# Narrower waits for X slots, earlier OR weight slices and a reordered last NOT half in a DLRM tower

**Trace summary.** The page is one execution under the profiler, slowest core; times in us unless marked ns, Lnnn a source line. Parts: engine busy times, 40 slices in busy tenths (PEclk is TensorE's granted clock), DMA queues, the critical chain, the costliest instruction groups (busy, mean ns, idle before and its releaser), DMA issues.

```text
span 2235.1 us, 26257 instructions
## 1 busy us (share of the span) xinstructions
PE 2104.3 (94%) x9264; PEld 941.8 (42%) x9264; DVE 1018.5 (46%) x1298; ACT 541.1 (24%) x637; POOL 611.7 (27%) x585
## 2 busy tenths in 40 slices
PE   7999999999999986997999799989979999999999
PEld 3444434444444432443444344434434444344443
DVE  8656646646656634564346345534541211212112
ACT  1653312313313311221222122122212112111121
POOL 0013322223233323553443444344321110101001
PEclk9999999999999998998999899989989999999999
DMA  7447677687597788773676476466749531625314
GB/s 322 106 158 227 204 225 213 195 266 204 190 276 214 205 223 261 151 154 87 121 138 122 110 135 129 78 135 129 130 169 228 104 94 40 113 64 103 94 28 94
DMA packets 413621, 348.60 MB, mean 156 GB/s; under 512 B 358816, under 2 KB 359072, under 8 KB 405492
## 3 DMA queue, kind: packets, MB, share of 16 engines
q1 hardware_dynamic: 332020, 168.74, 34.6%
q0 software_dynamic: 76032, 155.34, 24.1%
q10 hardware_dynamic: 5504, 23.63, 2.7%
HBM read 339.05 MB, written 50.42 MB: 174 GB/s over the span
## 4 chain that ended last, share of the span: by engine, by line
PE 63%; DMA 17%; DVE 9%; issue 8%; ACT 1%; POOL 1%; DVEq 0%; POOLq 0%; SPq 0%; ACTq 0%
PE mm L577 56%; DMA side<-in_table,stage 10%; DMA rows<-in_table,stage 5%; PE mm L587 5%; DVE piece L1066 3%; DVE part_max L1066 2%; PE tl L719 1%; DVE few L1066 1%; PE tl L713 1%; DMA Wt<-t_rows,stage 1%; DVE X L1229 1%; DMA X<-in_pair_w 0%; DVE Wt L1200 0%; DMA X<-in_w2ta 0%; DVE Hb L1182 0%
## 5 line engine op out<-in xcount | busy, mean ns | idle before, releaser
L577 PE MATMUL mm<-X,W 128*128 128x512 f16 x6144 | 1341.4, 381 | 93.9 <-issue 40.6
L577 PEld LDWEIGHTS mm<-X,W 128*128 128x128 f16 x6144 | 602.7, 98 | 832.7 <-issue 102.2
L577 PE MATMUL mm<-W,Hb 128*128 128x512 f16 x1536 | 337.7, 382 | 12.2 <-ACT acc L842 8.8
L404 POOL DMA_INDIRECT rows<-in_table,stage x160 | 175.4, 1096 | 547.3 <-DVE X L1146 141.2
L1182 DVE TENSOR_TENSOR Hb<-tmp,Hb 128x512 f16<-128x512 f32 x128 | 88.3, 690 | 445.2 <-ACT tmp L912 340.9
L577 PEld LDWEIGHTS mm<-W,Hb 128*128 128x128 f16 x1536 | 150.6, 98 | 198.0 <-ACT acc L842 10.4
L404 POOL DMA_INDIRECT side<-in_table,stage x128 | 141.4, 1105 | 202.7 <-DVE piece L1066 172.6
L577 PE MATMUL mm<-Hb,Fw 128*128 128x512 f16 x768 | 169.2, 379 | 0.5 <-DVE Hb L1363 0.5
L1200 DVE SCALAR_TENSOR_TENSOR Wt<-side,few,Wt 128x1024 f32<-128x1024 f32 x80 | 102.8, 1285 | 76.9 <-DMA side<-in_table,stage 68.6
L1066 DVE TENSOR_REDUCE piece<-side 128x1 f32<-128x1024 f32 x56 | 68.2, 1218 | 150.2 <-DMA side<-in_table,stage 149.9
L842 ACT ACTIVATE acc<-mm 128x512 f32<-128x512 f32 x64 | 38.2, 597 | 387.6 <-DVE mm L1270 387.6
(11 more groups left out here) (182 smaller groups left out, 1355.6 us busy)
## 6 DMA issues: line engine op xcount, KB each, us to landing
X<-in_pair_w SPq DMA_DIRECT2D x16, 1024.0 KB, 9.9
pair_split<-X SPq DMA_DIRECT2D x16, 1024.0 KB
t_rows<-acc ACTq DMA_DIRECT2D x32, 512.0 KB
W<-pair_split SPq DMA_DIRECT2D x16, 1024.0 KB, 17.4
W<-in_wn SPq DMA_DIRECT2D x2, 4096.0 KB, 18.1
rem_split<-rows SPq DMA_DIRECT2D x12, 512.0 KB
X<-in_w2ta SPq DMA_DIRECT2D x8, 512.0 KB, 10.2
X<-in_w2to SPq DMA_DIRECT2D x8, 512.0 KB, 3.3
```

The source lines that it names most:

```text
L404: return pool.indirect_dma_start(dst, None, source, bass.IndirectOffsetOnAxis(ap=index, axis=0), bounds_check=bound, oob_is_err=False)
L577: last = pe.matmul(bank, a(pa), b(pb), start=(n == 0), stop=(n == 3 * len(pairs) - 1))
```

**Old kernel.**

| what | us |
|---|---|
| median of 3 runs | 2261.21 |
| profiled execution, its own time | 2236.9 |
| its span | 2235.1 |
| PE busy (x9264 matmuls) | 2104.3 (94%) |
| DVE busy | 1018.5 (46%) |
| POOL busy | 611.7 (27%) |
| ACT busy | 541.1 (24%) |
| granted TensorE clock, mean | 0.976 |
| PE idle ahead of the first AND block | 23.75 |
| PE idle ahead of AND blocks 2, 3 and 4 | 12.43, 13.33, 13.09 |
| PE idle ahead of the first OR block | 16.72 |

**Computes.**

```python
t = tanh(relu(x_not @ Wn1 + bn1) @ Wn2 + bn2)        # fields 2 and 3, 1024 -> 1024 -> 1024
iv = field_vectors.at[:, not_idx, :].set(t)
# pair_fuse: v = concat(left, right), 2048 wide
and_out = relu(v_and @ Wa1 + ba1) @ Wa2 + ba2        # pairs (0,1) and (2,3)
or_out = relu(v_or @ Wo1 + bo1) @ Wo2 + bo2          # pair (4,5)
z = (and_out.sum(1) + or_out.sum(1) + einsum('bfh,f->bh', iv, remaining)) / count
h = relu(concat([z, dense_ctx]) @ W_top1 + b_top1)
h = relu(h @ W_top2 + b_top2)
y = h @ W_top3
```

**Change tried.** Three things change. The two semaphores `emptied` become one pair for tiles of the own block (soon_turned), one pair for tiles of the next block (next_turned) and one for each remainder store (rem_stored), and TensorE waits for those of the tiles it reads. The last AND block is written out of the loop, and the OR slice of group m - 1 is loaded once that group is done, between the turns of the block; before, the eight slices followed all turns. In the last NOT half the store of job 2 and the load of job 3 move ahead of the last turn, job 3 is read, scaled and split two groups later, and GpSimd issues two looks between the gathers of fresh rows.

```diff
--- before.py
+++ after.py
@@ -59,13 +59,32 @@
 R0_OR = R0_AND + BLOCKS * R_AND
 
 TURNED_NOT = 16 * (R0_AND // RT)
-EMPTIED_AND = 16 * (1 + BLOCKS * R_AND // 2)
 TURNED_OR = 16 * (1 + BLOCKS * R_OR // RT)
 
 AND_ORDER = ([("pair", n) for n in range(7)] + [("rest", 0)] + [("pair", n) for n in range(7, 12)] + [("rest", 1)]
              + [("pair", n) for n in range(12, TILES_AND)] + [("rest", 2), ("rest", 3)])
 PAIR_AT = {n: r for r, (kind, n) in enumerate(AND_ORDER) if kind == "pair"}
 REST_AT = {t: r for r, (kind, t) in enumerate(AND_ORDER) if kind == "rest"}
+SOON = 2 * RT
+
+
+def same_use(r):
+    kind, n = AND_ORDER[r]
+    return [p for p, (k, v) in enumerate(AND_ORDER) if k == kind and
+            (p % 2 == r % 2 and (v < SOON) == (n < SOON) if kind == "pair" else v == n)]
+
+
+def uses(r):
+    return 16 * len(same_use(r))
+
+
+def uses_to(r):
+    kind, n = AND_ORDER[r]
+    token = (n >= SOON) if kind == "pair" else (n >= 2)
+    return 16 * (same_use(r).index(r) + 1 + token)
+
+
+NEXT_LAST = [max(PAIR_AT[n] for n in range(SOON, TILES_AND) if PAIR_AT[n] % 2 == q) for q in range(2)]
 SPLITS_AT = [(0, 1), (2,), (3,), (4,), (5,), (6, 7), (8,), (),
              (9, 10), (11,), (12, 13), (14,), (15,), (16,), (17,), (18,)]
 
@@ -249,7 +268,14 @@
         pair_step = sem("pair_step")
         high, taken = sem("high"), sem("taken")
         turned_not = [sem(f"turned_not{t}") for t in range(RT)]
-        emptied = [sem(f"emptied{s}") for s in range(2)]
+        soon_turned = [sem(f"soon_turned{q}") for q in range(2)]
+        next_turned = [sem(f"next_turned{q}") for q in range(2)]
+        rem_stored = [sem(f"rem_stored{t}") for t in range(RT)]
+
+        def emptied_by(r):
+            kind, n = AND_ORDER[r]
+            return (soon_turned if n < SOON else next_turned)[r % 2] if kind == "pair" else rem_stored[n]
+
         turned_or = [sem(f"turned_or{s}") for s in range(RT)]
         tl_full, tl_freed = sem("tl_full"), sem("tl_freed")
         h1_ready = sem("h1_ready")
@@ -288,7 +314,7 @@
                     sp.dma_start(W[:, KT * 2 * H:2 * KT * 2 * H].bitcast(fp32), wn2).then_inc(wn2_in, 16)
                     sp.dma_start(bnb, bn2.partition_broadcast(P)).then_inc(bn2_in, 16)
 
-                    for q, s in enumerate(t_stored + [and_out, y_out, job_stored] + emptied + turned_or):
+                    for q, s in enumerate(t_stored + [and_out, y_out, job_stored] + next_turned + turned_or + rem_stored[2:]):
                         sp.dma_start(token[q:q + 1, :], consts[0:1, :]).then_inc(s, 16)
             sp.wait_ge(rem_ready, 17)
             for t in range(RT):
@@ -338,14 +364,15 @@
             job_load(last, 2)
             for t in range(RT - 1):
                 turn_next(last, 1, t)
+            job_store(last, 2)
+            job_load(last, 3)
+            turn_next(last, 1, RT - 1)
             sp.wait_ge(job_stored, 16 * (1 + KT))
             first_slice(0)
-            turn_next(last, 1, RT - 1)
-            first_slice(1)
-            job_store(last, 2)
-            job_load(last, 3)
             for t in range(RT):
                 turn(not_halves[t], turned_not[t], R0_AND - RT + t, 1, t)
+                if t == 1:
+                    first_slice(1)
             for m in range(2, KT // 2):
                 first_slice(m)
             job_store(last, 3)
@@ -353,19 +380,30 @@
                 first_slice(m)
             sp.wait_ge(job_stored, 16 * (1 + PAIR_SLICES))
 
-            with sp.Fori(0, BLOCKS) as i:
-                for r, (kind, n) in enumerate(AND_ORDER):
-                    if kind == "pair":
-                        turn(and_halves[r % 2], emptied[r % 2], R0_AND + r, 2 * (1 - n // (2 * RT)) + n % (2 * RT) // RT,
-                             n % RT, i, R_AND)
-                    else:
-                        sp.wait_ge(taken, i * R_AND + (R0_AND + r + 1))
-                        sp.dma_start(rem_split[bass.ds(i * BLOCK + n * P, P), :], and_halves[r % 2]).then_inc(emptied[r % 2], 16)
-            for m in range(KT):
-                sp.wait_ge(mm_full, G0_AND + (BLOCKS - 1) * G_AND + KT + m + 1)
-                pair_slice(m, KT + m)
-            for q in range(2):
-                sp.wait_ge(emptied[q], EMPTIED_AND)
+            def and_turn(i, r):
+                kind, n = AND_ORDER[r]
+                if kind == "pair":
+                    turn(and_halves[r % 2], emptied_by(r), R0_AND + r, 2 * (1 - n // (2 * RT)) + n % (2 * RT) // RT,
+                         n % RT, i, R_AND)
+                else:
+                    sp.wait_ge(taken, i * R_AND + (R0_AND + r + 1))
+                    sp.dma_start(rem_split[bass.ds(i * BLOCK + n * P, P), :], and_halves[r % 2]).then_inc(emptied_by(r), 16)
+
+            with sp.Fori(0, BLOCKS - 1) as i:
+                for r in range(R_AND):
+                    and_turn(i, r)
+            for pair in range(AND_PAIRS):
+                for m in range(KT):
+                    for r in SPLITS_AT[pair * KT + m]:
+                        and_turn(last, r)
+                    if pair and m:
+                        sp.wait_ge(mm_full, G0_AND + last * G_AND + KT + m)
+                        pair_slice(m - 1, KT + m - 1)
+            sp.wait_ge(mm_full, G0_AND + last * G_AND + 2 * KT)
+            pair_slice(KT - 1, 2 * KT - 1)
+            and_turn(last, R_AND - 1)
+            for r in [max(PAIR_AT[n] for n in range(SOON) if PAIR_AT[n] % 2 == q) for q in range(2)] + NEXT_LAST + sorted(REST_AT.values()):
+                sp.wait_ge(emptied_by(r), (BLOCKS - 1) * uses(r) + uses_to(r))
             sp.wait_ge(taken, R0_OR)
             sp.wait_ge(wt_out, 16)
             sp.dma_start(Wt[:, :], wt_split).then_inc(wt_back, 16)
@@ -481,8 +519,12 @@
                         next_rows(3)
                         for s in range(2):
                             hold(t_stored[s], 16 * (1 + NOTS * RT // 2))
-                        for t in range(RT):
-                            first_fresh(t)
+                        look(7)
+                        first_fresh(0)
+                        first_fresh(1)
+                        look(8)
+                        first_fresh(2)
+                        first_fresh(3)
                     over_partitions(X_JOB + 1, 1, asked + 3 - (1 if last and j == 1 else 0), i, 3 * NOTS)
                     if not (last and j == 1):
                         next_rows(3)
@@ -492,7 +534,7 @@
                         for t in range(RT):
                             first_fresh(t)
                             look(7 + t)
-                    for k in range(7 + (RT if last and j == 0 else 0), SEEN // NOTS):
+                    for k in range(7 + ((RT, 2)[j] if last else 0), SEEN // NOTS):
                         look(k)
 
             with pool.Fori(0, BLOCKS - 1) as i:
@@ -545,7 +587,7 @@
                         add_part(i, p)
 
             used = BLOCKS * TILES_AND // ROWS
-            hold(emptied[1], EMPTIED_AND)
+            hold(emptied_by(R_AND - 1), (BLOCKS - 1) * uses(R_AND - 1) + uses_to(R_AND - 1))
             hold(part_done, 1 + BLOCKS * PARTS_BLOCK)
             with pool.Fori(0, BLOCKS) as i:
                 for s in range(2):
@@ -652,7 +694,7 @@
 
                         for q in range(2):
                             r = max(PAIR_AT[n] for n in range(slot * RT, (slot + 1) * RT) if PAIR_AT[n] % 2 == q)
-                            pe.wait_ge(emptied[q], i * (8 * R_AND) + 16 * (r // 2 + 2))
+                            pe.wait_ge(soon_turned[q], i * uses(r) + uses_to(r))
 
                     def vectors_whole():
                         slot_whole(1)
@@ -661,7 +703,7 @@
                         slot_whole(0)
                     else:
                         for q in range(2):
-                            pe.wait_ge(emptied[q], i * (8 * R_AND) + 16)
+                            pe.wait_ge(next_turned[q], i * uses(NEXT_LAST[q]) + 16)
                     for m in range(KT):
                         g = G0_AND + pair * KT + m
                         pe.wait_ge(slice_in[m], 16)
@@ -677,9 +719,8 @@
                     top_group(g % RING, m, Fs, Hb, None if m else sums_split).then_inc(mm_full, 1)
 
 
-            pe.wait_ge(act_freed, G0_OR)
             for q in range(2):
-                pe.wait_ge(emptied[q], EMPTIED_AND)
+                pe.wait_ge(next_turned[q], (BLOCKS - 1) * uses(NEXT_LAST[q]) + uses_to(NEXT_LAST[q]))
             with pe.Fori(0, BLOCKS) as i:
                 for q in range(RT):
                     pe.wait_ge(turned_or[q], i * 32 + 16)
@@ -687,6 +728,7 @@
                 for m in range(KT):
                     pe.wait_ge(slice_in[m], 32)
                     if m < RING:
+                        pe.wait_ge(act_freed, G0_OR - RING + m + 1)
                         pe.wait_ge(dve_freed, i * (2 * MT1) + (MT1 + m + 1))
                     else:
                         pe.wait_ge(act_freed, i * KT + (G0_OR + m - RING + 1))
@@ -848,7 +890,7 @@
```

(11 more changed lines are left out.)

**After the run.** New time over old: 0.9709, so faster.

| | before | after |
|---|---|---|
| median, us | 2257.88 (4 runs, 2245.11 to 2268.57) | 2180.38 (4 runs, 2172.99 to 2199.93) |
| ratio, 95% interval | | 0.9709 (0.9672 to 0.9746) |
| profiled span, us | 2235.1 | 2178.8 |
| PE busy, us | 2104.3 | 2100.4 |
| first AND product starts at, us | 856.67 | 862.14 |

In the profiled runs the gain lies wholly behind the first AND product: 1378.4 - 1316.7 = 61.7 us. Up to that product the profiled run of after is 5.5 us later than that of before, and it is already late when the half whose order was changed reaches its second layer (791.17 against 783.56 us), behind NOT blocks whose part of the program the change leaves alone.

What follows compares the result with a forecast made beforehand. TensorE was taken to bound the kernel, busy 2104.3 of 2235.1 us, so its idle gaps counted. Gains 37 + 4 + 17.5 + 20 = 78 us, less 4: 2261 - 74 = 2187 us, 8 in 10 between 2168 and 2212.

Steps and rivals of the forecast that it cites:

- OR slices: Start of OR, 16.7 us late: slices issued within the last AND block land in time, 16 us plus 1.5 for slow start.
- AND gaps: Starts of AND blocks 2 to 4: gaps of 12.4, 13.3, 13.1 us shrink to about 0.5 each, 37 us plus 4.
- Stalls inside the blocks: Inside AND blocks: ScalarE drains the first group some 23 us late, pair 1's tile has 3 us to spare; 4 us off.
- Last NOT half: Before AND: weight job loaded some 15 us earlier, takes end near 828 not 849, AND starts near 836 not 856.7; 20 us.
- the 4 us held back: Taken off the 78 us sum for late ScalarE drains and 8 MB of slices beside the last AND block's gathers.
- its three gains: AND block starts 37 + 4 us, OR start 17.5 us, last NOT half 20 us.

**Why the time was within the range, and which step was wrong.**

The main cause of the gain is shown: TensorE no longer waits at the start of an AND block for a store of a remainder tile that its products do not read. With that one wait put back the kernel took 2220.26 us, 0.990 of the kernel before on the same chip, against 0.971 for the changed kernel; the three gaps were 13.38, 13.77 and 12.16 us and ended with that very store, and the part from the first AND product to the end grew by 43.5 us. The second cause is the early OR slices: with them issued behind the turns again the kernel took 2197.98 us, 0.982 of the kernel before, and that part grew by 16.3 us. Together 59.8 of the 61.7 us by which the part shrank.

- **AND gaps: right.** Forecast: 37 us of idle and 4 us of half pace would go, as the products do not read the remainder tile whose store they waited for. Measured: the gaps 12.43, 13.33 and 13.09 us went to nothing, 768 matmuls take 165.92 us in place of 167.26 to 167.92, and the wait put back costs 43.5 us against the 41 forecast. In the changed kernel that store is issued at 1061.16 us, 9.6 us behind the start of the block that used to wait for it. The granted clock was 0.50, 1.2 GHz, for the first 4 us behind a gap in which TensorE had done nothing for 12.2 us, and 1.00, 2.4 GHz, at the same place without it. The Trainium skill (TensorE: Matmul & The Clock Gate, section "Wait — 56ns, not 53.3ns?") gives a matmul of 512 columns 426.7 ns between starts at the low clock and 215.7 ns at the high one; these traces agree, with 10 matmuls in those 4 us and 165.92 us / 768 = 216 ns.
- **OR slices: right.** The weight slices of OR, issued within the last AND block, land in time: 17.5 us forecast, 16.3 us measured.
- **Stalls inside the blocks: too many allowed for.** 4 us were taken off because ScalarE would drain a block's first products some 23 us late, a tile for pair 1 came with only 3 us to spare, and 8 MB of slices would travel with the last block's gathers. (In the rows it read, 856.67 to 881.12 us, that lag is 24.5 us.) The drain was late, at 1073.17 for a block begun at 1051.56 (21.6 us), and TensorE stopped inside AND blocks only once, for 0.24 us. The 4 PSUM banks hold 4 groups of about 10.4 us, 41.5 us in all, which is more than that lag.
- **Last NOT half: wrong, 20 us forecast, next to nothing gained.** The stretch from the half's second layer to the first AND product took 71.0 us against 73.1, a difference within the spread of such profiles. The step that failed: "it lets the four takes end near 828 us instead of 849". It took VectorE's wait of 17.8 us for a late load to be what delays the takes. But the takes stand in VectorE's program behind looks at gathered rows, one or two per step, and VectorE waited up to 7.1 us for the gather of one. With the load on time these waits grew from 19.0 to 27.7 us, and the last take ended at 849.70 us. Counted within the stretch that is 6.9 us sooner, not 21, and 4.8 of the 6.9 us were lost behind it: the forecast kept 7.6 us from the last take to the first AND product, and it took 12.4. Why that part grew is not shown. What delays the takes was shown by moving the four of them ahead of those looks: they then ended at 829.43 us, the gap ahead of AND fell from 29.37 to 4.82 us and the kernel took 2165.89 us (0.966 of the kernel before). In that kernel the later looks are also gathered later, out of the way of the DMA transposes, and how much of the gain is due to that was not parted. An explanation by full DMA engines (95% busy there) did not stand: with the takes ahead they moved 289 GB/s in the first 46 us of the stretch, where they had moved 244; with the data of five DMA transposes halved the stretch stayed at 72.3 us; and with looks of an eighth of the width VectorE waited as long as with full ones, 27.6 us.
- VectorE does its work in program order: in the changed kernel a take whose input was complete at 824.35 us ran only at 833.87, behind two reads that waited for their rows. The Trainium skill (DVE: scalar operands, raw-bit mode, write accounting and state across instructions, section "Flops that outlive an instruction") says that VectorE's queue is a single one and in order. This trace agrees.
- **Why the sum still came out near.** Forecast 2261 - 74 = 2187 us, measured 2180.38. The 20 us that never came were covered by the 4 us held back, by 3 us more than forecast from AND and OR, and by the spread of the runs: the medians are 77.5 us apart, but the interval of the ratio means 57 to 74 us of 2258, and the traces show 61.7 us behind the first AND product. Taken alone that would be about 2196 us. The forecast of the total was near by luck as far as these 20 us go; two of its three gains were sound.

**What to carry to other kernels.**

Where one semaphore counts several kinds of work on a buffer, look at what was counted last at each wait: if the consumer does not read that item, give it a semaphore of its own; here one such wait was worth 14.5 us a block (43.5 us over three), 1.4 to 2.1 of them for the slow clock behind the gap. When a wait of an in-order engine is removed, walk through everything that stands between it and the operation that matters, and ask what each of those waits for; if the next wait is for data that nobody needs soon, move the operation ahead of it. Judge a part of a change by its own stretch of the trace and not by the total, which can be right with a part wrong.

**What the runs showed that was not expected.**

- Gathers of 128 floats a row made VectorE wait as long as gathers of 1024 (27.6 against 27.7 us for the looks of the same window), though they landed a little sooner (medians of 7.1 and 6.5 us from issue against 8.2 and 9.0). A look's gather is issued only when VectorE has read the look two before it, as there are two buffers; in the changed kernel GpSimd stood 7.21 us for such a read at 831.91 us. That this ring, and not the bytes, sets the pace is an argument and was not tested.
- Five DMA transposes into X with half the data did not shorten the way from the last NOT half's second layer to the first AND product (72.3 us, of which 7.0 behind the last take).
- That stretch varied, with the reordered half, from 66.7 to 78.8 us between profiles of kernels whose programs are the same up to there, while the part behind it was steady: 1315.6, 1315.7, 1316.4 and 1316.7 us in the four kernels that have the new waits and early slices and an unchanged order of takes. That the part is so steady is what lets single profiles show the 43.5 and 16.3 us.
